# Moving the gate-up product and the final residual add of a sandwich layer from VectorE to GpSimd

**Trace summary.** One profiled execution on the slowest core, in us unless ns is written; L12 is line 12 of the kernel. 1 busy time (PEld: TensorE's weight loads), 2 busy tenths in 40 slices (PEclk: granted clock), 3 DMA queues, 4 the chain that ended last, 5 costly groups with the idle time before them and its releaser, 6 DMA issues.

```text
span 5879.3 us, 60966 instructions; the slowest of 8 cores (5828.4 to 5879.3 us)
## 1 busy us (share of the span) xinstructions
PE 3510.6 (60%) x14338; PEld 1419.3 (24%) x14338; DVE 2706.4 (46%) x4787; ACT 1375.0 (23%) x2710; POOL 440.4 (7%) x822
## 2 busy tenths in 40 slices
PE   0033367777775445777777547585858585757585
PEld 0022123222221122222222113131313131313131
DVE  6554411221211532212211357676767676767675
ACT  0033114544543012445445101010101010101010
POOL 0012000000002000000000201010101010101010
PEclk9999967776776766777777679797979897979798
DMA  7787200000001420000000235656565656565656
GB/s 230 216 267 227 75 8 6 7 7 6 6 7 20 130 55 7 7 6 6 11 6 3 52 108 179 208 172 215 172 202 175 201 180 202 181 203 182 200 186 208
DMA packets 305689, 667.18 MB, mean 113 GB/s; under 512 B 46280, under 2 KB 62664, under 8 KB 304328
## 3 DMA queue, kind: packets, MB, share of 16 engines
q1 hardware_dynamic: 163112, 335.62, 19.1%
q10 hardware_dynamic: 87552, 184.59, 10.0%
q0 software_dynamic: 54688, 143.07, 7.1%
HBM read 536.87 MB, written 130.02 MB: 113 GB/s over the span
## 4 chain that ended last, share of the span: by engine, by line
DVE 28%; PE 27%; issue 15%; DMA 14%; ACT 13%; DVEq 1%; POOL 1%; ACTq 1%; SPq 0%; POOLq 0%
PE pS L180 16%; PE pU L180 7%; ACT big L643 7%; PE pT L180 4%; DVE ln2f L949 3%; DVE wsB L945 3%; DVE ln2f L952 3%; DVE jF L932 3%; ACT jF L936 3%; DVE jF L1078 3%; DVE i16a L1081 2%; DMA wsB<-s_t 2%; DMA l_all<-rrow 2%; DMA wsA<-s_wd 1%; DMA s_wd<-wsA 1%
## 5 line engine op out<-in xcount | busy, mean ns | idle before, releaser
L180 PE MATMUL pS<-big,wsA 128*128 128x512 bf16 x4096 | 951.4, 387 | 148.5 <-DVE ln2f L952 115.2
L180 PE MATMUL pS<-wsA,big 128*128 128x512 bf16 x2048 | 569.6, 427 | 444.6 <-DVE big L1086 294.9
L180 PE MATMUL pU<-big 128*65 128x512 bf16 x1280 | 566.0, 492 | 379.3 <-ACT big L643 353.4
L180 PEld LDWEIGHTS pS<-big,wsA 128*128 128x128 bf16 x4096 | 389.6, 99 | 708.4 <-issue 298.5
L572 DVE TENSOR_REDUCE statq<-big 128x8 f32<-128x512 bf16 x128 | 87.5, 684 | 900.8 <-ACT big L564 706.6
L180 PE MATMUL pS<-wqk,big 128*128 128x256 bf16 x2048 | 400.5, 378 | 136.8 <-DVE qkbuf L607 88.0
L643 ACT ACTIVATE big<-pT,mbias 128x512 bf16<-128x512 f32 x640 | 411.3, 685 | 216.2 <-PE pS L180 119.1
L643 ACT ACTIVATE big<-pS,mbias 128x512 bf16<-128x512 f32 x640 | 413.0, 693 | 18.1 <-PE pS L180 18.1
L180 PEld LDWEIGHTS pS<-wsA,big 128*128 128x128 bf16 x2048 | 195.8, 105 | 803.6 <-issue 672.3
L936 ACT ACTIVATE jF<-jF 128x512 f32<-128x512 f32 x256 | 161.3, 630 | 866.2 <-DVE jF L932 866.1
L180 PEld LDWEIGHTS pU<-big 128*65 128x65 bf16 x1280 | 156.5, 122 | 817.7 <-issue 808.3
(11 more groups left out here) (173 smaller groups left out, 4076.8 us busy)
## 6 DMA issues: line engine op xcount, KB each, us to landing
wsA<-s_wd ACTq DMA_DIRECT2D x512, 256.0 KB, 4.8
wsA<-s_wg SPq DMA_DIRECT2D x256, 256.0 KB, 2.8
wsA<-s_wu SPq DMA_DIRECT2D x256, 256.0 KB, 3.4
s_t<-wsB POOLq DMA_DIRECT2D x256, 256.0 KB, 2.3
wsB<-s_t SPq DMA_DIRECT2D x256, 256.0 KB, 3.9
wsB<-x_in SPq DMA_DIRECT2D x64, 512.0 KB, 4.0
wsB<-s_x SPq DMA_DIRECT2D x64, 512.0 KB, 4.9
wsB<-wg ACTq DMA_DIRECT2D x32, 512.0 KB, 5.6
```

The source lines that it names most:

```text
L180: e.matmul(o, l, r, start=a, stop=b, tile_position=t_, skip_group_check=True),
```

**Starting point.**

- time, median of 3 runs: 5881.77 us (5870.22 to 5884.94)
- profiled execution, its own time: 5880.87 us
- span of the slowest core in it: 5879.3 us
- TensorE busy (matmul): 3510.6 us, 60%
- VectorE busy: 2706.4 us, 46%
- ScalarE busy: 1375.0 us, 23%
- GpSimd busy: 440.4 us, 7%
- L932, L945, L949, L952 each, 256 operations of 128x512 f32: about 177 us, 0.69 us for one
- L1048, 32 operations of 128x1024 f32: 39.2 us, 1.23 us for one

**Task.**

```python
gate = jax.nn.silu(_bitlinear(x, w_gate))
up = _bitlinear(x, w_up)
return _bitlinear(gate * up, w_down)
...
x = x + _layernorm(_L0_ffn_ref(_layernorm(x, axis=-1), ...), axis=-1)
```

**Change tried.** The product L945 and the residual add L1048 run on GpSimd instead of VectorE. The waits follow: max, min and the store wait for GpSimd's counter; the next chunk's first multiply, which overwrites jF32, waits for GpSimd's product instead of for the last min; the product also waits for the min of four chunks before and for GpSimd's own last operation; the epilogue's jF32 writer waits for GpSimd, and the second half waits for the GpSimd add as well.

```diff
             wcm = [("pt", tf1)]
-            if (c - 1, "vt") in g_f1:
-                wcm.append(("pv", g_f1[(c - 1, "vt")]))
+            if (c - 1, "gtw") in g_f1:
+                wcm.append(("pg", g_f1[(c - 1, "gtw")]))
+            else:
+                wcm.append(("pg", P.n("pg")))
...
-            OP("v", lambda e, slt=slt: e.tensor_tensor(tw(slt), jF32[:, 0:512],
+            if (c - 4, "vt") in g_f1:
+                wtw.append(("pv", g_f1[(c - 4, "vt")]))
+            wtw.append(("pg", P.n("pg")))
+            OP("g", lambda e, slt=slt: e.tensor_tensor(tw(slt), jF32[:, 0:512],
                                                        jF32[:, 512:1024], ALU.mult),
-               wtw, "pv")
-            vt = P.n("pv")
+               wtw, "pg")
+            gtw = P.n("pg")
+            g_f1[(c, "gtw")] = gtw
             OP("v", lambda e, slt=slt: e.tensor_tensor(ln2f[:, 0:512], ln2f[:, 0:512],
                                                        tw(slt), ALU.max),
-               [("pv", vt)], "pv")
+               [("pg", gtw)], "pv")
...
-            wst = [("pv", vt)]
+            wst = [("pg", gtw)]
...
                 OP("v", lambda e, pb=pb: e.tensor_scalar(jF32[:], pb[:], mv2[:, 0:1],
                                                          mv2[:, 3:4], ALU.subtract, ALU.mult),
-                   [("ps", srj)], "pv")
+                   [("ps", srj), ("pg", P.n("pg"))], "pv")
                 slo = tt % 2
-                OP("v", lambda e, slo=slo, sl=sl: e.tensor_tensor(
+                OP("g", lambda e, slo=slo, sl=sl: e.tensor_tensor(
                     outst(slo), xw(sl), jF32[:], ALU.add),
-                   [("pv", P.n("pv")), x1tok2] + g_ost[slo], "pv")
-                vfin = P.n("pv")
+                   [("pv", P.n("pv")), x1tok2, ("pg", P.n("pg"))] + g_ost[slo], "pg")
+                gfin = P.n("pg")
...
-                    [("pv", vfin)], queue="g")]
+                    [("pg", gfin)], queue="g")]
                 epi_v.append(("pv", P.n("pv")))
+                epi_v.append(("pg", gfin))
...
             if i2 < 4:
                 wq_ += list(g_f1[(28 + i2, "tok")])
+                wq_.append(("pv", g_f1[(28 + i2, "vt")]))
```

**Forecast.** VectorE's chain was taken to bound the gate/up chunks: +0.41 us each, +105 us over 256, with -19 us from epilogues, sum +86 us. Allowing for GpSimd nearer 1.1 us (+60), it put 5955 us, range 5895 to 6030.

**After the run.** Slower: a run takes 1.8% more time than it did.

The changed kernel takes 5981.0 us (median of 8 runs, 5978.18 to 5993.52), the kernel before, timed beside it, 5872.06 us (8 runs, 5861.97 to 5891.37): ratio 1.0185, 95% interval 1.0169 to 1.0201, about +109 us. The slowest core of the profiled execution spans 5976.6 us.

A forecast was written before the change was run, and what follows sets the result against it.

The forecast's parts named there:

- VectorE's chain sets the chunk, and the product stays in it: Gate/up chunks: VectorE's multiply, Silu, product, max, min set the 4.04 us; max and min still need the moved product.
- The price on GpSimd: Gate/up product: its time on GpSimd, estimated at 1.2 us, replaces 0.69 us on VectorE in each chunk.
- About 0.1 us for the further engine: Gate/up chunk: perhaps 0.1 us more for one more engine to be woken.
- 0.20 us back for the wait on the min: Next chunk's first scaling (L932) no longer waits for the min's completion: start gap 0.60 instead of 0.80 us.
- -19 us from the epilogues: Epilogues: adds leave VectorE, the cast L879 behind second halves starts some 2.4 us earlier, over 8 blocks; first halves uncounted.
- The sum: Whole kernel: +105 us from 256 chunks and -19 us from the epilogues, +86 us; put at 5955 us.
- The other side, GpSimd near 0.55 us: Gate/up product near 0.55 us on GpSimd: chunk falls about 0.2 us, kernel about 5810 us; faster given 0.10.
- TensorE's bound: Gate/up chunk: TensorE's work of 3.61 us, with 0.43 us idle, towards which a faster chunk would fall.

**Why the prediction was right.**

The main cause of the +109 us (ratio 1.0185, 1.0169 to 1.0201): in each of the 256 gate/up chunks the product was a link of the chain that sets the chunk's time, and on GpSimd it takes 1.255 us instead of 0.69. A chunk went from 4.04 to 4.50 us, and 256 x 0.46 us = 118 us. With the product over half of its columns, 0.54 us shorter, the chunk fell by 0.53 and 0.48 us by turns and the kernel by about 132 us.

- **VectorE's chain sets the chunk, and the product stays in it.** Right. The product alone on GpSimd gave 1.0229 (1.0209 to 1.0249). With max and min moved behind the next chunk's scalings, and TensorE let go by the scalings and not by the min, the kernel with the same 1.26 us product took 0.9760 (0.9735 to 0.9785) of the time of the kernel before; with that order and everything on VectorE it was 0.9746 (0.9725 to 0.9767).
- **The price on GpSimd, estimated at 1.2 us** from a write-only operation of the same size that takes 0.55 us. It measured 1.255 us, right to 0.06 us, which is 14 us over 256 chunks. The size is partly luck: two write passes would have been 1.1 us and three 1.65, and no row spoke for 1.2. The Trainium skill, "GPSIMD Engine Reference", section "4.1 Engine selection", puts elementwise operations with two inputs on GpSimd at about twice VectorE's time; the rows of this case agree, 1255 to 692 ns (1.8 times) for 512 columns and 2329 to 1225 ns (1.9 times) for 1024.
- **About 0.1 us for the further engine.** Right: from Silu to the product it is 0.97 us on GpSimd, 0.87 on VectorE.
- **0.20 us back for the wait on the min.** Right in the changed kernel, where the next scaling starts 0.61 us after the min instead of 0.79 to 0.80. It isn't a constant of the operation, though. With only this wait changed in the kernel before, the time fell by 24 us, not 51: TensorE also waits for the min, and its loop over two PSUM halves held the chunk at 3.94 us. In the changed kernel the direct chain takes 4.50 us. The loop there, from a min to TensorE's matmuls 0.84 us, their 3.61, 0.17 to the scaling and 3.90 to the min, would be 8.52 us for two chunks, 4.26 us each by this estimate; it stays below, and so the whole 0.20 came back.
- **-19 us from the epilogues,** with the cast behind a second half 2.4 us earlier and nothing for the first halves. Right to a few us. From the first statistics of a second half to the cast it took 8.90 us instead of 11.00 in the epilogues compared, 2.3 us less as a mean over the cores. After the first halves TensorE's next matmul came 0.4 us later, and the stretches between the gate/up stages became 16 us shorter in all over the kernel (1194 to 1178 us, means over the cores). Timed alone, the moved adds gave 0.9982 (0.9971 to 0.9993), about -11 us on the slowest core and -17 us averaged over the cores. One step was left out, and it is inside these numbers: GpSimd's add of 2.33 us holds up VectorE's one-column add behind it (0.16 us before, a mean of 0.55 us after, 1.74 us at most), and with it ScalarE and the normalization that wait for its result.
- **The sum.** As measured in the two traces, +118 us in the chunks and -16 us between the stages are +102 us; the spans of the 8 cores grew by 98 us on the mean (5856.5 to 5954.6), and the slowest core of the timed runs by 109 (99 to 118). The forecast's own sum was +86 us. It was then lowered to +73 us on the chance that GpSimd comes nearer to 1.1 us, with no row behind that. Of the 36 us from +73 to +109, 13 are the chunk (+0.46 us instead of +0.41, for the most part the price) and 13 this lowering; no run divides up the last 10. The time, 5981 us against 5955 forecast, lay inside the range of 5895 to 6030; it is only 26 us off because the kernel before came to 5872 us beside it, 10 us less than the forecast started from.
- **The other side, GpSimd near 0.55 us,** did not happen. The price of the moved operation was the question that decided the sign: by the terms above (price - 0.89 + 0.10 us) a chunk breaks even at 0.79 us. Half of the columns took 0.71 us, and the chunks came to 3.97 and 4.02 us by turns, just under the 4.04 of before. The 0.2 us a chunk that the forecast gave for 0.55 us is too much: TensorE's loop, which shortens by half of what the price does, would hold the chunk at about 3.9 us (an estimate: (8.52 - 1.255 + 0.55) / 2), 0.13 us under 4.04.
- **TensorE's bound** was put at 3.61 us, the busy time of a block of 16 matmuls standing alone. Back to back, with max and min deferred, the chunks ran at 3.45 to 3.48 us, so the room under VectorE's chain was 0.57 us a chunk and not 0.43.

**What to carry to other kernels.**

An operation moved to an idle engine saves time only where the engine it leaves has other work to do meanwhile; find what stands behind it in the queue, and whether that needs its result. Here VectorE lost 224 us of work and the kernel 109 us, while moving two operations that were not needed at once behind the next chunk's scalings, on the same engine, and letting TensorE go by the scalings, brought 149 us. How much of that is the order and how much TensorE's earlier start was not tested. With the old order the direct chain would have stood at about 3.84 us (4.04 less the 0.20 of the wait) even with TensorE free; by this estimate the step from there to 3.45 us needs the new order. When a wait is relaxed, look for the second loop that waits for the same event (here TensorE's, over the two PSUM halves) before counting the whole gain.

**What the runs showed of the hardware.**

- A GpSimd operation with two SBUF inputs took 714, 1255 and 2329 ns for 256, 512 and 1024 f32 columns: these three lie on 0.18 us and 2.1 ns a column.
- A VectorE tensor_tensor with both inputs in SBUF that came up while such an operation ran was held up until it ended, over one column as well as over 512. The one-column add took up to 1.74 us and ended within 0.02 us of GpSimd's; the min of 0.69 us took 1.57 us, which is GpSimd's remaining 1.03 us and 0.54 us of its own. The max, which had begun 0.55 us ahead of GpSimd's product and overlapped it by 0.13 us, kept its 0.68 us. VectorE operations with their input in PSUM (statistics 0.70 us, a copy of 512 columns 0.69 us) or with a single one in SBUF (the aggregation of the statistics, 0.21 us) kept their times beside GpSimd's adds. The Trainium skill, "SBUF — State Buffer", section "Who interferes with whom", says that a VectorE instruction with two SBUF inputs contends with a GpSimd instruction that reads SBUF, through the read interface that they share; by that rule the one-column add waits and the statistics don't, and these traces agree.
- A VectorE operation that waits for its predecessor to be complete started 0.79 to 0.80 us after it, one that doesn't 0.60 to 0.61 us (operations of 0.69 us).
